# Aggregation by halves and the first layernorm of one group under the other's aggregation, in an eight-core graph network kernel

## The chip, the cores and the metric

The kernel runs on the 8 cores of one Trainium2 chip. Each core does 8 of the 64 batches by itself, with no exchange between cores. The time is that of the slowest core on the device, in microseconds (us), the median of several runs. A profiled execution gives a trace of every core; the rows here are those of its slowest core.

## The reference

```python
x = layernorm(x + L0(x, adj))     # edge attention over 256 edges, 4 heads, then @ W_out.T
x = layernorm(x + L1(x, adj))     # two graph products, then LSTM sweeps over windows
x = layernorm(x + L2(x, adj))     # (x + h) / 2, h of two graph convolutions
x = layernorm(x + L3(x, adj))     # causal attention with adj as an additive mask
# L0: Y = segment_sum(attn * Xv[:, dst], src);  return Y @ W_out.T
# L1: h = relu(adj @ (x @ Wg0 + bg0));  h = relu(adj @ (h @ Wg1 + bg1))
#     for p in 1..4: an LSTM over windows of p nodes, its last state written back
```

x is 64 x 128 nodes x 128 features, fp32; the layernorm has no scale or shift and an epsilon of 1e-5.

## The kernel before

A core's 8 batches are two groups of four (`G = 2`, `GRP = 4`); a group's tile is 128 x 512 (four batches side by side), one PSUM bank (`bank(g, k)` is bank k of group g). The program is written out by hand for each engine, in the order in which the engine is to work, with semaphores between engines; there is no scheduler. SyncE loads all inputs in the first 18 us.

The part around the change, in the order of each engine:

VectorE (`block.vector`): reciprocal of the softmax totals, `attT`, and for each group two products `wv` of 512 columns (L983), `wv_ok` once a group. Then the operands of the bias rows, which carry a fp32 value as a high and a low fp32r part (`one_rows`, `gate_bias`, `rb_lo`, `rb_rows`, `rs_hi`, `rs_lo`, `rs_rows`, `rs_plain`, L991 to L1009). Then `layernorms(0, ...)`: `moments_of` of group 0 and of group 1 (four bn_stats L1018, four bn_aggr L1021, `var_eps` L1026), and only then `normalise` of both groups (L1039, eight tiles `x1`).

TensorE (`block.tensor`): `residual_input(g)` puts x0 under the result in `bank(g, 1)` with a fp32 product by the identity (L522); aggregation by source node of a group when its whole `wv` is there (L552); projection by `wout` onto the residual (L408, `project`); nine products of `warm` that nobody reads (`KEEP_WARM`, L420); the rank-one bias products (L562, L568). Then four steps, each for group 0 and then for group 1: `x1` by adj, by `wg0`, `h1` by adj, by `wg1` (L579), every step followed by a 512-wide copy or relu of ScalarE (`evacuate`, L795; L803 for the last). Then the LSTM (`UNITS`, L589): gates of group 0, of group 1 and so on in turn, with ScalarE's tanh (L810, L819) and VectorE's products (L1058 to L1076).

GpSimd (POOL): the index work at the start; `inverse_roots(j)` (L377), a power of -0.5 for the first two layernorms; between them `spread_even_nodes` (L385 to L389).

ScalarE (`block.scalar`): the copies; for the last two layernorms `root_of` (Sqrt, L862), whose function is in another table set than Exp and Tanh, so that sets are loaded at L884, L888 and L893; VectorE's `inverse_root` takes the reciprocal (L1031). The last stretch is `keep_x2T`, `three_x2`, `relu_h1`, `keep_n2`, roots, `keep_x3T`, `keep_queries`, `exponentials`, `keep_pT`, `result`.

```python
for g in range(G):
    pe.wait_ge(S["wv_ok"], g + 1)
    for b in range(GRP):
        for c in range(EC):
            m = mm(tile(bank(g, 0), b), tile(wv[:, g, c, :], b), src_oh[:, c, :],
                   start=c == 0, stop=c == EC - 1)
    m.then_inc(S["y_mm"], 1)
```

Of the kernel before, what the change touches and what calls it, by code (L numbers as in the profile page):

```python
# [25 lines left out]
P = 128  # L26
# [7 lines left out]
KEEP_WARM = 9  # L34
# [11 lines left out]
def build(nc, B, E, HEADS, SKIPS, xt, xn, idx, w_q, early, late, lstm_w, lbias, row_bias, const, out):  # L46
# [16 lines left out]
    with ctx:  # L63
# [10 lines left out]
        def sb_early(name, shape, dt=F32):  # L74
# [6 lines left out]
        x0 = sb("x0", [P, B, P])  # L81
        idx_i = sb("idx_i", [P, E + 2 * EC], I32)
# [89 lines left out]
            for n, at in zip(later, places + [None] * len(later))]  # L172
# [7 lines left out]
        var_eps = sb("var_eps", [P, 4, G, GRP])  # L180
        mhalf = sb("mhalf", [P, GRP])
        rstd = sb("rstd", [P, 4, G, GRP])
        root = sb("root", [P, 2, G, GRP])
        shift = sb("shift", [P, G, GRP])
# [3 lines left out]
                 "ident_ok ones_ok iota_ok mask_ok heads_ok own_dve own_pool var_ok rstd_ok perm_ok onehot_ok "  # L188
                 "row_ok sorted_ok ends_ok src_ok logadj_ok log_mm logrow_ok picked_ok one_mm one_ok reset_ok apad_ok q_mm qhi_ok qlo_ok "
                 "z_mm z_ok l_ok v_mm vhi_ok v_ok logit_mm diff_ok exp_ok ext_mm ext_ok total_mm vd_mm wv_ok y_mm y_ok r1_mm "  # L190
                 "x1_ok ax1_mm ax1_ok h1_mm h1_ok ah1_mm ah1_ok h2_mm h2_ok rs_mm rs_ok rsrows_ok w3_mm w3_ok "
# [126 lines left out]
        def _(pool):  # L318
# [55 lines left out]
            def inverse_roots(j):  # L374
                for g in range(G):
                    pool.wait_ge(S["var_ok"], G * j + g + 1)
                    nc.gpsimd.tensor_tensor(rstd[:, j, g, :], var_eps[:, j, g, :], mhalf[:],  # L377
                                            ALU.pow).then_inc(S["rstd_ok"], 1)
# [14 lines left out]
            inverse_roots(0)  # L393
            for g in range(G):
                spread_even_nodes(g)
            inverse_roots(1)
# [3 lines left out]
        def _(pe):  # L400
# [144 lines left out]
            pe.wait_ge(S["s_x0"], 16)  # L545
            for g in range(G):
                residual_input(g)
            for g in range(G):
                pe.wait_ge(S["wv_ok"], g + 1)
                for b in range(GRP):  # L550
# [4 lines left out]
            for g in range(G):  # L555
                pe.wait_ge(S["y_ok"], g + 1)
                project(bank(g, 1), y_s[:, g, :], wout, start=False).then_inc(S["r1_mm"], 1)

            keep_warm(KEEP_WARM, bank(1, 2))
# [5 lines left out]

            for g in range(G):
                project(bank(g, 2), x1[:, g, :], adjT, ready="x1_ok", g=g).then_inc(S["ax1_mm"], 1)
                mm(bank(g, 1), rb_rows[:, 1, :], per_group_row(rs_plain[:]), start=True, stop=False,  # L568
                   skip_group_check=True)
            for g in range(G):  # L570
                pe.wait_ge(S["ax1_ok"], g + 1)
                project(bank(g, 3), ax1[:, g, :], wg0, start=False).then_inc(S["h1_mm"], 1)

            for g in range(G):
                pe.wait_ge(S["h1_ok"], g + 1)
                project(bank(g, 0), h1[:, g, :], adjT_plain).then_inc(S["ah1_mm"], 1)
            for g in range(G):
# [159 lines left out]
        def _(act):  # L737
# [5 lines left out]
            nc.scalar.preload_act_table_set("natural_log")  # L743
# [53 lines left out]
            evacuate(y_s, 0, "y_mm", "y_ok")  # L797
            evacuate(ax1, 2, "ax1_mm", "ax1_ok")
            evacuate(h1, 3, "h1_mm", "h1_ok", ACT.Relu)
            evacuate(ah1, 0, "ah1_mm", "ah1_ok")  # L800
            for g in range(G):
                act.wait_ge(S["h2_mm"], g + 1)
                activation(h_all[:, batches(g), :], by_batch(bank(g, 1)), ACT.Relu).then_inc(S["h2_ok"], 1)  # L803
# [18 lines left out]
            for unit in UNITS:  # L822
                gates(*unit)
                squash(*unit)

# [33 lines left out]
            def root_of(j, g):  # L859

                act.wait_ge(S["mv_ok"], G * (j - 2) + g + 1)
                activation(root[:, j - 2, g, :], moments[:, j, g, :, 1], ACT.Sqrt,  # L862
                           bias=ln_eps[:, j - 2:j - 1]).then_inc(S["root_ok"], 1)

            load_set = nc.scalar.preload_act_table_set

# [9 lines left out]
            keep_x2T(0)  # L876
            three_x2(0)
# [15 lines left out]
            load_set("sqrt_and_others")  # L893
            keep_pT(1)
            root_of(3, 0)
            result(0)
            root_of(3, 1)
# [4 lines left out]
        def _(dve):  # L902
# [49 lines left out]
            for n in range(2 * G):  # L952
# [20 lines left out]
            dve.wait_ge(S["total_mm"], 1)  # L973
            totals = ps[:, 4, 0:E].rearrange("p (c n) -> p c n", c=EC)[:, :, 0:GRP * G * HEADS]\
                .rearrange("p c (j r) -> p c j r", j=GRP)
            for g in range(G):
# [4 lines left out]
                for c in range(EC):  # L981
                    dve.wait_ge(S["vd_mm"], EC * g + c + 1)
                    m = v.tensor_tensor(wv[:, g, c, :].rearrange("p (h d) -> p h d", h=GH),  # L983
                                        bank(g, 2 + c).rearrange("p (h d) -> p h d", h=GH),
                                        attT[:, c, g, :].rearrange("p (h o) -> p h o", o=1)
                                        .broadcast_to([P, GH, DH]), ALU.mult)
                m.then_inc(S["wv_ok"], 1)


            dve.wait_ge(S["rbhi_ok"], 1)  # L990
            v.tensor_scalar(one_rows[:], ones[:], m_hi1, None, ALU.mult)  # L991

            dve.wait_ge(S["s_lb"], 16)
            done(v.tensor_tensor(gate_bias[:], lb[:, 0], lb[:, 1], ALU.add))
            v.tensor_scalar(gate_bias[:, :, 0:SLOT_G], gate_bias[:, :, 0:SLOT_G], 0.5, None,
                            ALU.mult).then_inc(S["bias_ok"], 1)
# [18 lines left out]
            def moments_of(j, g, src):  # L1015
# [6 lines left out]
                if j >= 2:  # L1022
                    m.then_inc(S["mv_ok"], 1)
                    return
                done(m)
                v.tensor_scalar(var_eps[:, j, g, :], moments[:, j, g, :, 1], LN_EPS, None,  # L1026
                                ALU.add).then_inc(S["var_ok"], 1)

            def inverse_root(j, g):
# [233 lines left out]
```

## Time and profile before

| | |
|---|---|
| median of 3 runs | 119.93 us (119.84 to 120.08) |
| the profiled execution | 120.21 us, span of its slowest core 118.3 us |
| spans of the 8 cores | 117.3 to 118.3 us |
| TensorE busy | 107.4 us (91%), 647 products' records |
| VectorE, ScalarE, POOL busy | 69.8 us (59%), 66.7 us (56%), 16.6 us (14%) |
| chain that ended last | TensorE 58%, VectorE 24%, ScalarE 12% |

The span runs from a core's first instruction to its last; the time of the execution is 1.9 us longer than the span. Shares are averages over the whole span: what holds a stretch must be read from that stretch. A fp32 product appears as two records of TensorE, a fp32r or bf16 one as one. TensorE's records are pipelined, so that one ends after the next has been issued.

### The profile page before, as it was taken

The page shows a single profiled execution, that of the slowest core. Times are in us where ns is not written, and L with a number is a line of the kernel's source. Part 1 is how long each engine was busy: PE and PEld are TensorE (multiplying, and loading weights), DVE is VectorE, ACT ScalarE, POOL GpSimd, SP SyncE. Part 2 cuts the span into 40 slices and gives each one's busy share as a digit, 9 for nine tenths or more (in the row PEclk, how much of TensorE's full clock was granted, in tenths as well). Part 3 has the DMA queues.
Part 4 walks back from the last instruction along what each step waited for, and adds up shares of the span by engine and source line. Part 5 has one row for each costly group of instructions (what it writes and reads, how often), then busy time and mean ns, then how long its engine had stood idle before and what let it go on. Part 6 is the DMA issues. An engine that isn't in the chain of part 4 may idle for free.

```text
span 118.3 us, 1823 instructions; the slowest of 8 cores (117.3 to 118.3 us)
## 1 busy us (share of the span) xinstructions
PE 107.4 (91%) x647; PEld 82.9 (70%) x647; DVE 69.8 (59%) x245; ACT 66.7 (56%) x166; POOL 16.6 (14%) x42
## 2 busy tenths in 40 slices
PE   6999989999899998999899989998899997999910
PEld 2398767795795456889899979986847853585700
DVE  0853984999900155263767475567972088679670
ACT  4047975040266797566768767864335363657671
POOL 6945400003300036100000000003030000000000
PEclk9999999999999999999999999999999999999996
DMA  4799970000000000000000000000000000000013
GB/s 80 181 313 301 326 252 0 0 3 0 0 6 0 0 3 0 0 0 0 0 6 0 0 0 0 0 6 0 3 0 0 0 0 0 0 6 0 0 51 126
DMA packets 2312, 4.91 MB, mean 42 GB/s; under 512 B 512, under 2 KB 896, under 8 KB 2304
## 3 DMA queue, kind: packets, MB, share of 16 engines
q1 hardware_dynamic: 2016, 4.74, 13.0%
q8 instruction: 5, 0.08, 0.3%
q10 hardware_dynamic: 288, 0.07, 0.3%
q14 instruction: 3, 0.02, 0.1%
HBM read 4.28 MB, written 0.52 MB: 41 GB/s over the span
## 4 chain that ended last, share of the span: by engine, by line
PE 58%; DVE 24%; ACT 12%; issue 2%; ACTq 0%; DVEq 0%
PE ps L589 20%; PE ps L408 10%; PE ps L420 4%; DVE stats L1018 4%; ACT gate_t L810 4%; DVE wv L983 2%; PE ps L700 2%; DVE moments L1021 2%; PE ps L467 2%; PE ps L680 2%; ACT tanh_c L819 2%; PE ps L429 2%; PE ps L611 2%; PE ps L651 2%; PE ps L579 2%
## 5 line engine op out<-in xcount | busy, mean ns | idle before, releaser
L810 ACT ACTIVATE gate_t<-ps,gate_bias 128x128 f32<-128x128 f32 (+3 forms) x72 | 25.3, 421 | 5.0 <-PE ps L589 4.5
L589 PE MATMUL ps<-hid,lw 128*128 128x128 f32 (+2 forms) x96 | 15.2, 307 | 0.5 <-DVE hid L1076 0.4
L589 PEld LDWEIGHTS ps<-hid,lw 128*128 128x128 f32 x96 | 13.4, 191 | 1.5 <-DVE hid L1076 1.1
L589 PE MATMUL ps<-h_all,lw 128*128 128x256 f32 (+1 forms) x40 | 11.9, 450 | 0.0
L377 POOL TENSOR_TENSOR rstd<-var_eps,mhalf 128x4 f32<-128x4 f32 x4 | 4.1, 1016 | 52.4 <-DVE var_eps L1026 52.4
L589 PEld LDWEIGHTS ps<-h_all,lw 128*128 128x128 f32 x40 | 7.5, 188 | 4.5 <-issue 3.3
L819 ACT ACTIVATE tanh_c<-gate_t 128x128 f32<-128x128 f32 (+2 forms) x18 | 6.2, 344 | 7.1 <-DVE gate_t L1066 6.2
L1058 DVE SCALAR_TENSOR_TENSOR gate_t<-gate_t 128x512 f32<-128x512 f32 (+3 forms) x8 | 3.7, 457 | 10.3 <-ACT gate_t L810 10.3
L420 PE MATMUL ps<-warm 128*128 128x512 bf16 x23 | 8.0, 511 | 1.1 <-DVE warm L912 1.1
L589 PE MATMUL ps<-h_quads,lw 128*128 128x128 f32 x60 | 7.9, 278 | 0.5 <-DVE h_quads L1076 0.5
L589 PEld LDWEIGHTS ps<-h_quads,lw 128*128 128x128 f32 x60 | 7.2, 192 | 0.9 <-DVE h_quads L1076 0.9
L589 PE MATMUL ps<-h_thirds,lw 128*128 128x168 f32 x44 | 7.2, 311 | 0.3 <-DVE h_thirds L1076 0.3
L1061 DVE SCALAR_TENSOR_TENSOR input_gated<-gate_t 128x128 f32<-128x128 f32 (+2 forms) x12 | 3.9, 326 | 5.6 <-ACT gate_t L810 5.6
L589 PEld LDWEIGHTS ps<-h_thirds,lw 128*128 128x128 f32 x44 | 6.7, 188 | 0.7 <-issue 0.6
L1076 DVE SCALAR_TENSOR_TENSOR hid<-gate_t,tanh_c 128x128 f32<-128x128 f32 (+2 forms) x12 | 3.9, 328 | 4.9 <-ACT tanh_c L819 4.9
L420 PEld LDWEIGHTS ps<-warm 128*128 128x128 bf16 x23 | 2.7, 122 | 5.3 <-issue 3.3
L1018 DVE BATCH_NORM_STATS2 stats<-ps 128x6 f32<-128x128 f32 x24 | 5.3, 285 | 1.3 <-PE ps L700 0.9
L1039 DVE TENSOR_SCALAR x<-ps,moments,rstd 128x128 f32<-128x128 f32 x16 | 5.4, 403 | 0.4 <-POOL rstd L377 0.4
L408 PE MATMUL ps<-we,x 128*128 128x128 f32 x32 | 4.8, 292 | 0.3 <-DVE x L1039 0.3
L408 PEld LDWEIGHTS ps<-we,x 128*128 128x128 f32 x32 | 4.4, 192 | 0.9 <-DVE x L1039 0.8
L408 PEld LDWEIGHTS ps<-wl,h1T 128*128 128x128 f32 x32 | 4.0, 191 | 1.0 <-issue 1.0
L856 ACT ACTIVATE p<-ps,nmax 128x128 f32<-128x128 f32 x8 | 2.8, 365 | 3.3 <-DVE nmax L1128 3.3
(198 smaller groups left out, 208.4 us busy)
## 6 DMA issues: line engine op xcount, KB each, us to landing
lw<-lstm_w SPq DMA_DIRECT2D x3, 512.0 KB, 10.5
wl<-late SPq DMA_DIRECT2D x1, 704.0 KB, 9.8
xT<-xt SPq DMA_DIRECT2D x2, 256.0 KB, 4.6
x<-xn SPq DMA_DIRECT2D x1, 512.0 KB, 6.9
out<-o_s SPq DMA_DIRECT2D x2, 256.0 KB, 2.1
we<-early SPq DMA_DIRECT2D x1, 256.0 KB, 4.8
lw<-lstm_w SPq DMA_DIRECT2D x1, 256.0 KB, 7.2
rb<-row_bias SPq DMA_DIRECT2D x1, 192.0 KB, 5.9
```

The lines of the kernel that those rows point to most:

```text
L377: nc.gpsimd.tensor_tensor(rstd[:, j, g, :], var_eps[:, j, g, :], mhalf[:], ALU.pow).then_inc(S["rstd_ok"], 1)
L408: m = mm(tile(dst, b), tile(src_s, b), w, start=start, stop=True, skip_group_check=not start)
L420: mm(at, warm[:], per_group_row(warm[:]), start=True, stop=True)
L589: m = mm(gate_at(k, g, q), lw[:, mat, q, :], h, start=opens and opens_bank(k, q), stop=True, skip_group_check=True)
L810: m = activation(gate_out(k, g, q), gate_at(k, g, q), ACT.Tanh, scale=0.5 if p == 1 else 0.25, bias=gate_bias[:, p - 1, q:q + 1])
L819: activation(tanh_of(k, g), cell_of(k, g), ACT.Tanh, scale=0.5).then_inc(S["l_tanh"], 1)
L856: activation(tile(p3[:, g, :], b), tile(bank(g, 2), b), ACT.Exp, bias=nmax[:, r:r + 1], accum_out=rowsum[:, r:r + 1]).then_inc(S["p_ok"], 1)
L1018: m = v.bn_stats(stats[:, j, g, b, :], src(b))
L1039: v.tensor_scalar(tile(dst, b), src(b), moments[:, j, g, b, 0:1], rstd[:, j, g, b:b + 1], ALU.subtract, ALU.mult).then_inc(S[ok], 1)
L1058: v.scalar_tensor_tensor(out=cell, in0=i, scalar=1.0, in1=gg, op0=ALU.add, op1=ALU.mult).then_inc(S["l_cell"], 1)
L1061: v.scalar_tensor_tensor(out=input_gated[:, g, 0:w], in0=i, scalar=1.0, in1=gg, op0=ALU.add, op1=ALU.mult)
L1076: return v.scalar_tensor_tensor(out=out, in0=one, scalar=1.0, in1=other, op0=ALU.add, op1=ALU.mult)
```

## The change

It changes the order and the division of the work from the attention's weighted values to the LSTM, and the way in which the inverse roots are computed.

- `wv` is made in halves of a group (two products of 256 columns each); TensorE aggregates by halves; the last half of group 1 comes after the projection of group 0. `y_s` of group 1 is copied in halves.
- x0 is split into `x0_hi` (ScalarE) and `x0_lo` (VectorE for group 0, POOL for group 1), and `residual_input` is two fp32r products in place of one fp32 product. `rs_hi` is made by ScalarE, `rb_lo` and `rs_lo` by POOL. `one_rows` and `gate_bias` move behind the first layernorm.
- `KEEP_WARM` is gone.
- VectorE does statistics and normalisation of group 0, then the statistics of group 1; ScalarE writes the `x1` tiles of group 1. The graph products alternate between groups; `second_weights(1)` stands behind the LSTM gates of group 0. Half of the copies and relus between the steps are VectorE's.
- Inverse roots are exp(-0.5 ln(v)) on ScalarE in a table set that holds both, but for that of x2 of group 0, which is POOL's as before. The loads at L884, L888 and L893 are gone; two new ones stand before the first and after the last gate.

```diff
@@ VectorE @@
+            dve.wait_ge(S["x0hi_ok"], 1)
+            v.tensor_tensor(x0_lo[:, batches(0), :], x0[:, batches(0), :], x0_hi[:, batches(0), :],
+                            ALU.subtract).then_inc(S["x0lo0_ok"], 1)
             for g in range(G):
...
-                for c in range(EC):
-                    dve.wait_ge(S["vd_mm"], EC * g + c + 1)
-                    m = v.tensor_tensor(wv[:, g, c, :].rearrange("p (h d) -> p h d", h=GH),
...
-                m.then_inc(S["wv_ok"], 1)
...
-            done(v.tensor_tensor(rb_lo[:], rb[:], rb_hi[:], ALU.subtract))
-            done(v.tensor_scalar(rb_lo[:], rb_lo[:], m_lo2, None, ALU.mult))
+                for half in range(2):
+                    for c in range(EC):
+                        dve.wait_ge(S["vd_mm"], EC * g + c + 1)
+                        m = v.tensor_tensor(wv[:, g, c, cols].rearrange("p (h d) -> p h d", d=DH),
...
+                    m.then_inc(S["wv_ok"], 1)
+            dve.wait_ge(S["rowlow_ok"], 1)
             v.scalar_tensor_tensor(out=rb_rows[:], in0=rb_hi[:], scalar=m_hi2, in1=rb_lo[:], op0=ALU.mult, op1=ALU.add)
-            dve.wait_ge(S["rs_ok"], 1)
-            done(v.tensor_copy(rs_hi[:], rs_s[:]))
-            done(v.tensor_tensor(rs_lo[:], rs_s[:], rs_hi[:], ALU.subtract))
-            done(v.tensor_scalar(rs_lo[:], rs_lo[:], m_lo1, None, ALU.mult))
...
-            layernorms(0, lambda g: bank(g, 1), "r1_mm", x1, "x1_ok")
+            dve.wait_ge(S["r1_mm"], 1)
+            moments_of(0, 0, tiles(bank(0, 1)))
+            dve.wait_ge(S["rstd_ok"], 1)
+            for b in range(GRP):
+                normalise_tile(0, 0, b, tiles(bank(0, 1)), x1[:, 0, :]).then_inc(S["x1_ok"], 1)
+            dve.wait_ge(S["r1_mm"], 2)
+            moments_of(0, 1, tiles(bank(1, 1)))
+            dve.wait_ge(S["rstd_ok"], 2)
+            minus_mean(0, 1, x1_shift[:]).then_inc(S["x1shift_ok"], 1)
+            dve.wait_ge(S["h1_mm"], 1)
+            v.tensor_scalar(h1[:, 0, :], bank(0, 3), 0.0, None, ALU.max).then_inc(S["h1v_ok"], 1)
+            dve.wait_ge(S["ax1_mm"], 2)
+            v.tensor_copy(ax1[:, 1, :], bank(1, 2)).then_inc(S["ax1v_ok"], 1)
...
+            dve.wait_ge(S["h2_mm"], 2)
+            v.tensor_scalar(h_all[:, batches(1), :], by_batch(bank(1, 1)), 0.0, None, ALU.max).then_inc(S["h2v_ok"], 1)
@@ TensorE @@
+            aggregate(0, 0)
+            aggregate(0, 1)
+            aggregate(1, 0)
+            pe.wait_ge(S["y_ok"], 1)
+            project_back(0, 0)
+            project_back(0, 1).then_inc(S["r1_mm"], 1)
+            pe.wait_ge(S["y_ok"], 2)
+            aggregate(1, 1)
+            project_back(1, 0)
+            pe.wait_ge(S["y_ok"], 3)
+            project_back(1, 1).then_inc(S["r1_mm"], 1)
-            keep_warm(KEEP_WARM, bank(1, 2))
...
+            first_spread(0)
+            first_weights(0)
+            first_spread(1)
+            second_spread(0)
+            first_weights(1)
+            second_weights(0)
+            second_spread(1)
...
                 if p == 1:
-                    pe.wait_ge(S["h2_ok"], g + 1)
+                    pe.wait_ge(S[("h2_ok", "h2v_ok")[g]], 1)
...
+                if (k, g) == UNITS[0]:
+                    second_weights(1)
@@ POOL @@
+            pool.wait_ge(S["x0hi_ok"], 2)
+            nc.gpsimd.tensor_tensor(x0_lo[:, batches(1), :], x0[:, batches(1), :], x0_hi[:, batches(1), :],
+                                    ALU.subtract).then_inc(S["x0lo1_ok"], 1)
+            pool.wait_ge(S["s_const"], 16)
+            pool.wait_ge(S["rbhi_ok"], 1)
+            done(nc.gpsimd.tensor_tensor(rb_lo[:], rb[:], rb_hi[:], ALU.subtract))
+            nc.gpsimd.tensor_scalar(rb_lo[:], rb_lo[:], m_lo2, None, ALU.mult)
+            done(nc.gpsimd.tensor_tensor(rs_lo[:], rs_s[:], rs_hi[:], ALU.subtract))
+            nc.gpsimd.tensor_scalar(rs_lo[:], rs_lo[:], m_lo1, None, ALU.mult).then_inc(S["rowlow_ok"], 1)
@@ ScalarE @@
-            nc.scalar.preload_act_table_set("exp_and_others")
+            load_set("natural_log_exp_and_others")
...
+            copy(ident_r[:], ident[:])
...
+            copy(rs_hi[:], ps[:, 4, 0:P]).then_inc(S["rs_ok"], 1)
+            for g in range(G):
+                copy(x0_hi[:, batches(g), :], x0[:, batches(g), :]).then_inc(S["x0hi_ok"], 1)
...
+            def inverse_root(j, g, n):
+                act.wait_ge(S["mv_ok"], G * j + g + 1)
+                activation(log_var[:, j, g, :], moments[:, j, g, :, 1], ACT.Ln,
+                           bias=ln_eps[:, 0:1] if j == 2 else ln_eps[:, 1:2]).then_inc(S["root_ok"], 1)
+                act.wait_ge(S["root_ok"], n)
+                activation(rstd[:, j, g, :], log_var[:, j, g, :], ACT.Exp, scale=-0.5).then_inc(S["rstd_ok"], 1)
+            inverse_root(0, 0, 1)
+            copy(ax1[:, 0, :], bank(0, 2)).then_inc(S["ax1_ok"], 1)
+            inverse_root(0, 1, 2)
+            act.wait_ge(S["x1shift_ok"], 1)
+            for b in range(GRP):
+                activation(tile(x1[:, 1, :], b), tile(bank(1, 1), b), ACT.Identity, bias=x1_shift[:, b:b + 1],
+                           scale=rstd[:, 0, 1, b:b + 1]).then_inc(S["x1s_ok"], 1)
+            copy(ah1[:, 0, :], bank(0, 0)).then_inc(S["ah1_ok"], 1)
+            activation(h1[:, 1, :], bank(1, 3), ACT.Relu).then_inc(S["h1_ok"], 1)
+            activation(h_all[:, batches(0), :], by_batch(bank(0, 1)), ACT.Relu).then_inc(S["h2_ok"], 1)
+            copy(ah1[:, 1, :], bank(1, 0)).then_inc(S["ah1_ok"], 1)
+            load_set("exp_and_others")
             for unit in UNITS:
                 gates(*unit)
                 squash(*unit)
+            load_set("natural_log_exp_and_others")
...
             keep_x2T(0)
+            inverse_root(1, 1, 3)
             three_x2(0)
...
-            load_set("sqrt_and_others")
-            root_of(2, 0)
+            inverse_root(2, 0, 4)
             keep_x3T(0)
-            root_of(2, 1)
-            load_set("exp_and_others")
+            inverse_root(2, 1, 5)
```

The waits of ScalarE's copies on TensorE are left out where they only name the product that is copied.

## Rows read from the trace of the kernel before

**Rows 1.** The page's slices: TensorE's granted clock, tenths, 40 equal slices.
```profile
PEclk9999999999999999999999999999999999999996
```

**Rows 2.** The chain of waits: start us, us, what.
```profile
1.11 5.30 PE ps L420 x12
...
20.28 1.29 DVE wv L983 x2
...
22.10 1.29 DVE wv L983 x2
...
24.82 0.62 DVE rb_rows L999
...
26.27 0.35 DVE rs_rows L1004
...
26.98 0.71 DVE stats L1018 x4
...
27.72 0.39 DVE moments L1021 x4
...
38.47 2.71 PE ps L589 x6
...
47.33 8.94 PE ps L589 x44
```

**Rows 3.** Timeline, 17 to 47 us: start, us, engine, line, operation, what.
```profile
19.94 1.88 PE L522 MATMUL ps<-x,ident 128*128 128x512 f32 x4
...
21.66 3.83 PE L552 MATMUL ps<-by_src,wv 128*128 128x128 f32 x32
...
27.18 2.11 PE L420 MATMUL ps<-warm 128*128 128x512 bf16 x9
...
31.28 0.48 PE L568 MATMUL ps<-rs_plain,rb_rows 128*128 128x512 f32 x1
...
31.56 0.60 ACT L795 ACTIVATE ax<-ps 128x512 f32<-128x512 f32 x1 [5.44 <-PE ps L408]
...
43.22 0.48 POOL L385 COPY h_thirds<-h_all 128x168 f32<-128x168 f32 x1 [12.41 <-DVE h_all L1076]
...
45.94 0.43 DVE L1058 SCALAR_TENSOR_TENSOR gate_t<-gate_t 128x256 f32<-128x256 f32 x1
45.97 0.75 POOL L385 COPY h_thirds<-h_all 128x168 f32<-128x168 f32 x1 [0.95 <-DVE h_all L1076]
```

**Rows 4.** Groups of instructions by form: count, busy us, mean ns, idle before.
```profile
L377 POOL TENSOR_TENSOR rstd<-var_eps,mhalf 128x4 f32<-128x4 f32 x4 | 4.1, 1016 | 52.4 <-DVE var_eps L1026 52.4
...
L819 ACT ACTIVATE tanh_c<-gate_t 128x128 f32<-128x128 f32 x8 | 2.5, 309 | 3.0 <-DVE gate_t L1066 2.8
...
L819 ACT ACTIVATE gate_t<-gate_t 128x512 f32<-128x512 f32 x2 | 1.3, 630 | 0.1
...
L369 POOL TENSOR_SCALAR reset<-step 128x255 f32<-128x255 f32 x1 | 0.9, 875 | 0.1
...
L371 POOL TENSOR_TENSOR log_pick<-log_row,dst_src 128x256 f32<-128x256 f32 x1 | 0.7, 730 | 1.0 <-ACT log_row L774 1.0
```

**Rows 5.** Timeline, 85 to 116 us.
```profile
85.98 0.69 DVE L1113 COPY ax<-ps 128x512 f32<-128x512 f32 x1
...
87.05 1.37 DVE L1039 TENSOR_SCALAR x<-ps,moments,rstd 128x128 f32<-128x128 f32 x4 [0.38 <-POOL rstd L377]
...
100.50 1.28 ACT L888 ACT_TABLE_LOAD   x1
...
101.14 1.10 PE L414 MATMUL ps<-ident,x 128*128 128x128 f32 x4
...
101.80 0.60 ACT L831 ACTIVATE q<-ps 128x512 f32<-128x512 f32 x1
...
112.57 1.50 ACT L870 ACTIVATE o_s<-ps,shift,rstd 128x128 f32<-128x128 f32 x4 [0.44 <-DVE shift L1163]
...
114.11 0.30 ACT L862 ACTIVATE root<-moments,ln_eps 128x4 f32<-128x4 f32 x1
```

More of the change, by code:

```diff
@@ L33 @@
 WARM_UP = 12
-KEEP_WARM = 9
 STRIP = 32
@@ L81, in build @@
         x0 = sb("x0", [P, B, P])
+        x0_hi, x0_lo = sb("x0_hi", [P, B, P], F32R), sb("x0_lo", [P, B, P], F32R)
+        ident_r = sb("ident_r", [P, P], F32R)
         idx_i = sb("idx_i", [P, E + 2 * EC], I32)
@@ L521, in residual_input @@
             def residual_input(g):
-                mm(bank(g, 1), ident[:], x0[:, g * GRP:(g + 1) * GRP, :].rearrange("p b n -> p (b n)"),
-                   start=True, stop=False, skip_group_check=True)
+                pe.wait_ge(S[("x0lo0_ok", "x0lo1_ok")[g]], 1)
+                for part in (x0_hi, x0_lo):
+                    mm(bank(g, 1), ident_r[:], part[:, batches(g), :].rearrange("p b n -> p (b n)"),
+                       start=part is x0_hi, stop=False, skip_group_check=True)
             pe.wait_ge(S["v_ok"], 1)
@@ L544, in _, with aggregate @@
             at_targets(1, 1)
[L545 to L550, printed above, removed]
+            residual_input(0)
+            residual_input(1)
+            def aggregate(g, half):
+                pe.wait_ge(S["wv_ok"], 2 * g + half + 1)
+                for b in (2 * half, 2 * half + 1):
                     for c in range(EC):
@@ L554, in _, with project_back @@
                 m.then_inc(S["y_mm"], 1)
-            for g in range(G):
-                pe.wait_ge(S["y_ok"], g + 1)
-                project(bank(g, 1), y_s[:, g, :], wout, start=False).then_inc(S["r1_mm"], 1)
-            keep_warm(KEEP_WARM, bank(1, 2))
+            def project_back(g, half):
+                for b in (2 * half, 2 * half + 1):
+                    m = mm(tile(bank(g, 1), b), tile(y_s[:, g, :], b), wout, start=False, stop=True,
+                           skip_group_check=True)
+                return m
+            aggregate(0, 0)
[9 more added lines that the diff above has]
+            project_back(1, 1).then_inc(S["r1_mm"], 1)
             pe.wait_ge(S["rsrows_ok"], 1)
@@ L857, in exponentials @@
                                accum_out=rowsum[:, r:r + 1]).then_inc(S["p_ok"], 1)
[L859 to L865, printed above, removed]
             def result(g):
@@ L1021, in moments_of @@
                     m = v.bn_aggr(moments[:, j, g, b, :], stats[:, j, g, b, :])
[L1022 to L1029, printed above, removed]
-                dve.wait_ge(S["root_ok"], G * (j - 2) + g + 1)
-                done(v.reciprocal(rstd[:, j, g, :], root[:, j - 2, g, :]))
+                m.then_inc(S["mv_ok"], 1)
@@ L1042, in layernorms, with minus_mean @@
-            def layernorms(j, at, ready, dst, ok):
-                for g in range(G):
-                    dve.wait_ge(S[ready], g + 1)
-                    moments_of(j, g, tiles(at(g)))
-                for g in range(G):
-                    normalise(j, g, tiles(at(g)), dst[:, g, :], ok)
-            layernorms(0, lambda g: bank(g, 1), "r1_mm", x1, "x1_ok")
+                    normalise_tile(j, g, b, src, dst).then_inc(S[ok], 1)
+            def minus_mean(j, g, out):
+                return v.scalar_tensor_tensor(out=out, in0=moments[:, j, g, :, 0], scalar=-1.0, in1=rstd[:, j, g, :],
+                                              op0=ALU.mult, op1=ALU.mult)
@@ L1105, in _ @@
                     moments_of(1, 0, tiles(bank(0, 2)))
+                    dve.wait_ge(S["mv_ok"], G + 1)
+                    v.tensor_scalar(var_eps[:], moments[:, 1, 0, :, 1], LN_EPS, None, ALU.add).then_inc(S["var_ok"], 1)
             def moments_when(j, g, src, ready):
@@ L1160, in shift_for_result @@
             def shift_for_result(g):
-                inverse_root(3, g)
-                v.scalar_tensor_tensor(out=shift[:, g, :], in0=moments[:, 3, g, :, 0], scalar=-1.0,
-                                       in1=rstd[:, 3, g, :], op0=ALU.mult, op1=ALU.mult).then_inc(S["shift_ok"], 1)
+                dve.wait_ge(S["rstd_ok"], 6 + g)
+                minus_mean(3, g, shift[:, g, :]).then_inc(S["shift_ok"], 1)
             def half_of_result(g):
```

95 lines of the change are left out of this document (48 added, 47 removed).

## The prediction, made before the changed kernel ran

> **What bounds the kernel now.** I read four views. First the slices of the page, for TensorE's clock: it is at its full level in every slice but the last [rows 1], so before this change no stretch but the end is slowed by it. Then the chain of waits, from the weighted values to the LSTM [rows 2]. The reader is to see whose time it is: from 20.28 to about 30 us every piece is VectorE's (two pairs of wv products, 1.29 us a pair; the rows of rb and rs from 23.39 to 26.98; two rounds of statistics), and from there to 41.2 nearly every piece is TensorE's. After that come ScalarE and VectorE with the first cells, and from 47.33 TensorE again with 8.94 us in one piece. Third the timeline of 17 to 34 us [rows 3]: between the end of the first projections and the first x1 tile TensorE does nine products of `warm` (27.18, 2.11 us) that nobody reads. Whatever makes the first layernorm earlier is therefore gain, until TensorE's own queue or a copy between two of its steps holds the rest. Last the timeline of the end [rows 5], where a root stands before x2, x3 and the result.
>
> **Units of the sum.** A 128x512 fp32 product occupies TensorE 0.86 us (L522, two products from 19.94 to 21.66), eight 128x128 aggregations 1.8 us (L552), hence 0.89 for four, a 128x512 fp32r product 0.24 (L568) [rows 3]. A reader starts 0.28 us after TensorE's last issue (L568 issues at 31.28, the copy of ax1 starts at 31.56 [rows 3]); TensorE starts 0.04 after a writer. A 512-wide ScalarE copy is 0.60 [rows 3], a VectorE one 0.69 [rows 5]. ScalarE's tanh from SBUF is 630 ns at 512 columns and 309 at 128 [rows 4], a slope of 0.84 ns, so an Exp on 128x4 is about 0.21 us; the Ln has a pointer for its bias as the root has, 0.30 [rows 5]. Ln, Exp and two handovers: 0.55. Bounds: 0.40 and 0.62.
>
> **Aggregation by halves.** No row shows a 256-wide wv product. From below it is half of 0.645, 0.32, since an instruction has a fixed part; from above it is the 0.43 of VectorE's 256-wide product of cells [rows 3], which is counted from start to end, where neighbours overlap. I take 0.38, in the middle: 20.28 + 2 x 0.38 = 21.04 for the first half, 21.80 the second, then reciprocal and att (0.53, from 21.57 to 22.10 [rows 2]), 23.09 and 23.85. VectorE ends 0.46 later than the 23.39 of now; TensorE starts 0.5 earlier. TensorE: quarters from 21.08 to 22.86, third 23.13 to 24.02, projection of group 0 24.02 to 24.91, fourth quarter to 25.80. Its r1 is visible at 25.19. The residual through x0_hi and x0_lo costs 4 x 0.24 in place of 1.72, so it is through near 20.9; the old form would end at 21.66 and hold the first half. ScalarE's new casts (x0_hi, rs_hi, ident_r) lie in its idle time before 23.1, y_s.
>
> **The rows of rb and rs.** VectorE keeps rb_rows 0.62 and the two rs operations 0.71 [rows 2]: 23.85 + 1.35 = 25.20, just when r1 of group 0 comes. The low parts go to POOL, behind x0_lo of group 1. POOL's 256-wide product takes 730 ns, its 255-wide tensor_scalar 875 [rows 4]; scaled by width: 1.46 + 1.10 + 1.32 + 0.37 + 0.44 = 4.7 us. It starts when x0_hi is whole, about 18.9 (exp at 17.1, two casts, two 512-wide copies), and so ends at 23.6, 0.2 ahead of need. Bounds: without its fixed part per instruction in the wide ones, 23.0; if it is slowed as the h_thirds copy is, 0.75 against 0.48 us [rows 3], 26.2. I take 23.6. VectorE's rb_rows queues behind this wait, and behind it all statistics. The Trainium skill (GPSIMD Engine Reference, Key points) says that GpSimd and VectorE contend when VectorE is in a two-port mode or reads two SBUF inputs. The wv products read one input from PSUM, and by that rule the sum stays as it is; with the rule against them the 26.2 would hold.
>
> **Layernorm of group 0 under group 1.** Statistics and moments 1.14 (26.98 to 28.11 [rows 2]): 26.34. ScalarE first takes the fourth y_s quarter (26.08 to 26.49), so Ln and Exp end at 27.04. POOL's power was 1.0 [rows 4]. Four x1 tiles by 0.33 (x2's four take 1.37 with the tail of the last [rows 5]) to 28.36; TensorE's last tile is issued by 28.62, against 31.28: 2.7 us ahead. Statistics of group 1 to 29.58, Ln and Exp 30.13, shift 0.20 (two small operations fill the 0.44 before the result, [rows 5]) 30.33. The tiles are now ScalarE's: the first 0.46, then 0.35 each (1.50 for four [rows 5]), to 31.84; TensorE is through at 32.10.
>
> **Graph products in turn.** Rank-one product 32.34; second spread of group 0 33.23; first weights of group 1 34.12; second weights of group 0 wait for a copy (33.23 + 0.28 + 0.60 + 0.04 = 34.15) to 35.01; second spread of group 1, after relu, 35.04 to 35.93; gates of group 0 from 35.93, now 38.4 [rows 2]: 2.5 us ahead. But ahead of the gates of group 1 stands its second product: gates 0 end 38.51, product 39.37, VectorE's relu 39.65 to 40.34, gates of group 1 at 40.38 with 0.97 us of stall. Now they begin at 40.93 (the six records end at 41.18 [rows 2], about 0.25 after the last issue). So of 2.5 us there remain 0.55. The new table load (1.28, [rows 5]) ends at 38.2; gates 0 then use ScalarE to 40.2, and the cell waits for VectorE's relu anyway: covered by 0.9 us. POOL's spreading only follows h. After this the order is the old one, and 47.33 becomes 46.8.
>
> **Roots by logarithm, end.** x2 of group 1: VectorE's copy of ax2 ends at 86.67 [rows 5]; the power that freed 87.05 began 1.02 before it and var_eps 0.2 before that, so the moments are there at 85.8 and rstd at 86.4. So x2 starts at 86.69 in place of 87.05; TensorE was waiting for its last tile: 0.35 gained. The load after the last squash lies in ScalarE's wait for the transposes of x2. x3 of group 0: Exp and its handover take the place of the reciprocal and its own, 0.23 against about 0.2: nothing. After the root of x3, group 1, ScalarE loaded a table at 100.50 and took the queries at 101.80 [rows 5]; the copy of x3T that they need was through at 100.1, so their product of 0.86 is visible at 101.26 and scores can follow at 101.9, or behind the transposes of group 1 (last issue 102.0 [rows 5]): 102.0 in place of 102.45. Next, queries of group 1 wait for VectorE's x3T (102.24 + 0.03 + 0.69 + 0.04 = 103.0 in place of 103.34): 0.34 remain. The other two loads stood in ScalarE's waits for TensorE: nothing. At the result, Exp for reciprocal: 0.04 lost. End: 0.35 + 0.34 - 0.04 = 0.65.
>
> **Sum.** 0.55 + 0.65 = 1.2 us. The profiled execution took 120.21, so 119.0 on its terms; the median is 0.28 lower, 119.93, and so the forecast is 118.75, say 118.8.
>
> **Rivals.** A. POOL's low rows come late. For: VectorE works all the while, and one POOL copy was slowed by half. Against: the 0.2 us ahead. At 1.25 times it ends at 24.8, 0.95 late one to one: 119.7. At 1.56 times it is 2.35 late and the kernel ends at 121.1, slower; it decides at 25.05, where the 1.2 us are gone. B. The clock falls. The nine warm products are gone, and between 28.6 and 32.1 TensorE has work for about half the time. At the start twelve of them take 5.30 us, 0.44 each, and the nine of 27.18 take 0.23 each [rows 2, 3]: the level of 1.2 GHz doubles a product. If it holds over the 3.5 us from 32.1 it costs 1.75 or more to 3.5: about 120.7 to 122. Against it: no gap above 1 us. C. Each table load holds ScalarE twice as long. The Trainium skill (ScalarE: Activation LUTs, What ACT_TABLE_LOAD costs) gives about 2.66 us for a switch with its drain. Here the load starts at 100.50, lasts 1.28, and the queries start at 101.80 [rows 5]; the trace does not bear the rule out. With a load twice as long the first cells start 0.4 later, since 0.9 of it is covered, and the x2T copy between nothing and 1.28 later, say 0.7: 119.9. D. The early part gives nothing, since gates of group 1 wait longer than I think: eight halves at 0.43 cost 0.4 and two pairs of Ln and Exp at 0.62 another 0.14. Then only the end gains: 119.3. E. More is gained: two pairs at 0.40 give 0.3, and halves at 0.32 give 0.25 before POOL's 23.6 stops them, 0.48 and more if POOL is at 23.0: 118.2 to 117.9.
>
> **Chances.** The forecast with its own range 118.3 to 119.1: 0.52. D 0.16. A 0.15 (0.07 of it under 119.69, 0.03 within 0.2%, 0.05 slower). B 0.07, C 0.04, E 0.06. The range 118.1 to 120.0 leaves out B, the slow part of A and half of E, 0.15. 0.2% is 0.24 us, about what a measurement of this kernel can tell from no change. Faster (under 119.69): 0.52 + 0.16 + 0.06 + 0.07 = 0.81. Within: C and 0.03 of A, 0.07. Slower: B and 0.05 of A, 0.12.
>
> **What the trace of the changed kernel would show.** Quarters of aggregation from 21.0; rb_rows on VectorE straight behind wv at 23.85 (if it idles there, A); first x1 tile near 27.1; gates of group 0 near 35.9 and those of group 1 near 40.4 after a stall of about 1 us behind relu; the clock at its full level through 40 us (if not, B); ScalarE's first gate right behind its table load (if a gap of a us follows, C); queries of x3 0.5 us earlier against the moments. Wrong most likely is the length of the handovers between 28.6 and 35, since six of them stand in a row.

## The result, and the profile after it

The changed kernel takes 119.70 us (median of 11 runs, 119.33 to 120.10) against 120.15 us for the kernel before, timed on the same chips: ratio 0.9951, 95% interval 0.9933 to 0.9969. By the ratio that is 0.59 us faster (the two medians lie 0.45 apart), where 1.2 us was forecast.

The profile's absolute times mislead here. On each core the first work of the chain waits for transfers, and that start differs by up to 1 us between the cores of one execution. So I count from points inside the program, each the start of one instruction, read in the timeline of every core: the first scan of the logits (a), VectorE's first reciprocal of the totals (b), its first `hid` product of the LSTM (c), its first statistics of group 0 behind the LSTM (d), and ScalarE's last o_s group (e). Before and after, a stretch is the same on all eight cores within 0.05 us. The forecast's column is the kernel before less what the prediction gave to the stretch; 26.65 is 27.18 less the 0.53 by which 47.33 becomes 46.8.

| stretch, us, mean of 8 cores | before | forecast | after |
|---|---|---|---|
| scan to reciprocal, a to b | 4.44 | 4.44 | 4.37 |
| reciprocal to first hid, b to c | 27.18 | 26.65 | 27.35 |
| hid to statistics behind the LSTM, c to d | 33.40 | 33.40 | 33.40 |
| statistics to last o_s, d to e | 34.60 | 33.95 | 33.94 |
| sum | 99.62 | 98.44 | 99.06 |

The reader is to see that nearly the whole gain lies in the last stretch, where it is 0.66 for a forecast of 0.65, and that the reordered part, for which 0.55 was forecast, became 0.17 longer. The sum says 0.56 faster, the runs 0.59.

The chain of waits of the changed kernel (start us, us, what), where it answers to [rows 2]:

```profile
19.36 0.37 DVE inv_total L1034
...
19.75 0.40 DVE attT L1035
...
20.18 0.77 DVE wv L1041 x2
...
25.02 0.90 DVE stats L1063 x4
...
25.95 0.39 DVE moments L1066 x4
...
36.21 2.65 PE ps L620 x6
38.87 0.87 PE ps L602 x2
...
39.76 0.70 DVE h_all L1101
...
43.25 1.14 DVE gate_t L1109
...
47.19 8.07 PE ps L620 x40
```

The first normalisation and the graph products are early as intended: the gates of group 0 start at 36.05. But then the chain runs through the second product of group 1 (L602), VectorE's relu of it (L1101) and only then the gates of group 1. At 47.19 the piece of TensorE begins that began at 47.33 [rows 2]; but this trace's reciprocal is 0.30 earlier (19.36 for 19.66), so against the reciprocal the piece begins 0.16 later. Two pieces are longer than any of their kind before: attT 0.40 and the 512-wide cell product 1.14.

The timeline of the changed kernel around these two:

```profile
18.75 1.34 POOL L377 TENSOR_TENSOR x_lo<-x,x_hi 128x512 fp32r<-128x512 f32 x1 [5.40 <-ACT x_hi L825]
...
19.75 0.39 DVE L1035 TENSOR_TENSOR attT<-ex_t,inv_total 128x32 f32<-128x32 f32 x1
...
21.18 1.25 POOL L382 TENSOR_SCALAR rb_lo<-rb_lo,cst 128x384 f32<-128x384 f32 x1
...
21.89 0.19 DVE L1035 TENSOR_TENSOR attT<-ex_t,inv_total 128x32 f32<-128x32 f32 x1
...
22.95 0.61 POOL L384 TENSOR_SCALAR rs_lo<-rs_lo,cst 128x128 f32<-128x128 f32 x1
...
23.59 0.62 DVE L1048 SCALAR_TENSOR_TENSOR rb_rows<-rb_hi,cst,rb_lo 128x384 fp32r<-128x384 f32 x1
...
28.60 0.48 PE L589 MATMUL ps<-rs_plain,rb_rows 128*128 128x512 f32 x1
...
36.05 2.81 PE L620 MATMUL ps<-h_all,lw 128*128 128x512 f32 x6
...
36.85 1.28 ACT L865 ACT_TABLE_LOAD   x1
...
38.15 1.84 ACT L872 ACTIVATE gate_t<-ps,gate_bias 128x512 f32<-128x512 f32 x3
...
40.51 5.77 PE L620 MATMUL ps<-h_all,lw 128*128 128x512 f32 x19 [0.79 <-DVE h_all L1101]
...
43.19 0.64 POOL L395 COPY h_quads<-h_all 128x256 f32<-128x256 f32 x1
...
43.25 1.13 DVE L1109 SCALAR_TENSOR_TENSOR gate_t<-gate_t 128x512 f32<-128x512 f32 x1 [0.81 <-ACT gate_t L872]
```

The first attT runs while POOL subtracts x0_hi (written x_hi in the trace), and takes 0.39; the second runs beside POOL's scaling of rb_lo, and takes 0.19. In the kernel before, POOL is idle from 13.57 to 28.39, and the first attT takes 0.19:

```profile
20.06 0.19 DVE L979 TENSOR_TENSOR attT<-ex_t,inv_total 128x32 f32<-128x32 f32 x1
...
28.39 1.04 POOL L377 TENSOR_TENSOR rstd<-var_eps,mhalf 128x4 f32<-128x4 f32 x1 [14.82 <-DVE var_eps L1026]
```

The cell product meets POOL's copy of h_quads. In the kernel before, the same two met at 43.65 and shared the price the other way round:

```profile
43.65 0.87 DVE L1058 SCALAR_TENSOR_TENSOR gate_t<-gate_t 128x512 f32<-128x512 f32 x1 [0.50 <-ACT gate_t L810]
...
43.91 1.11 POOL L389 COPY h_quads<-h_all 128x256 f32<-128x256 f32 x1
```

The clock of the changed kernel stays at its full level, 2.4 GHz, from 28 to 40 us on all eight cores. On its slowest core (windows: busy us of TensorE, its loads, VectorE, ScalarE, POOL; granted clock, DMA share, GB/s):

```profile
26.00:28.00 2.00, 1.99 (x13) 1.46 (x12) 1.40 (x8) 0.79 (x3) 0.00 (x0) 1.00 0.00 0
28.00:30.00 2.00, 1.56 (x11) 1.20 (x11) 1.47 (x9) 1.01 (x3) 0.00 (x0) 1.00 0.00 0
30.00:32.00 2.00, 1.86 (x14) 1.51 (x13) 0.85 (x2) 1.58 (x5) 0.00 (x0) 1.00 0.00 0
```

### The profile page after: what moved, and what is told of

Its sections match the earlier page's. It is cut to its first block, busy times and chain, and to the rows that moved or that the text cites. A ratio compares the mean times of both kernels' runs of the same rounds, so it can differ in the third digit from the quotient of the medians.

```text
span 117.4 us, 1817 instructions; the slowest of 8 cores (116.6 to 117.4 us)
## 1 busy us (share of the span) xinstructions
PE 105.2 (90%) x638; PEld 81.6 (69%) x638; DVE 69.6 (59%) x238; ACT 68.9 (59%) x181; POOL 17.9 (15%) x44
## 4 chain that ended last, share of the span: by engine, by line
PE 58%; DVE 17%; ACT 14%; DMA 5%; issue 2%; SPq 1%; ACTq 0%; DVEq 0%
PE ps L620 22%; PE ps L414 9%; DMA we<-early 5%; ACT gate_t L872 4%; DVE stats L1063 3%; PE ps L560 3%; PE ps L473 2%; PE ps L420 2%; ACT tanh_c L881 2%; PE ps L708 2%; PE ps L642 2%; PE ps L713 2%; ACT o_s L925 2%; PE ps L684 2%; PE ps L682 2%
## 5 line engine op out<-in xcount | busy, mean ns | idle before, releaser
L426 PE MATMUL ps<-warm 128*128 128x512 bf16 x14 | 5.5, 566 | 1.1 <-DVE warm L965 1.1
L402 POOL TENSOR_TENSOR rstd<-var_eps,mhalf 128x4 f32<-128x4 f32 x1 | 1.2, 1207 | 34.1 <-DVE var_eps L1158 34.1
L426 PEld LDWEIGHTS ps<-warm 128*128 128x128 bf16 x14 | 1.8, 138 | 4.4 <-issue 3.3
L1070 DVE TENSOR_SCALAR x<-ps,moments,rstd 128x128 f32<-128x128 f32 x12 | 4.1, 403 | 0.6 <-ACT rstd L847 0.6
```

The source lines that it names most:

```text
L426: mm(at, warm[:], per_group_row(warm[:]), start=True, stop=True)
L1070: return v.tensor_scalar(tile(dst, b), src(b), moments[:, j, g, b, 0:1], rstd[:, j, g, b:b + 1], ALU.subtract, ALU.mult)
```

## The experiments

The timelines of this section are those of core 0. Stretches are means of eight cores where nothing else is said.

### Each part alone

```diff
 # the end alone, on the kernel before
...
-            load_set("sqrt_and_others")
-            root_of(2, 0)
+            inverse_root(2, 0, 2)
             keep_x3T(0)
-            root_of(2, 1)
-            load_set("exp_and_others")
+            inverse_root(2, 1, 3)
...
```

The roots of the result and that of x2, group 1, are replaced in the same way, and the table load after the last gate is there too.

> The kernel before with the roots of the last two layernorms and of x2, group 1, by logarithm; nothing of the early part is changed. Theory 1 (the early part gained nothing, and all of the change is at the end): 0.6 to 0.7 us faster than before, ratio about 0.9945, and the stretch from the first reciprocal of the totals to the first hid product stays at 27.2 us. Theory 2 (the early part gained its 0.5 us and the end gave less than its 0.65): 0.1 to 0.3 us faster.

Ratio 0.9937 (0.9911 to 0.9963), 0.76 us faster; b to c 27.18 and d to e 33.95. The end alone gives all that the whole change gives, within what the two intervals can tell. Theory 2 is out: its 0.3 us would be a ratio of 0.9975, above the interval.

```diff
 # the early part alone, on the changed kernel
...
-            inverse_root(2, 0, 4)
+            load_set("sqrt_and_others")
+            root_of(2, 0)
             keep_x3T(0)
-            inverse_root(2, 1, 5)
+            root_of(2, 1)
+            load_set("exp_and_others")
...
```

> The changed kernel with the old roots, tables and reciprocals at the end; all of its early part. Theory 1: the stretch from the first reciprocal to the first hid product is 27.35 us, 0.15 more than before, and the time is the same as before or up to 0.3 us slower. Theory 2: 0.3 to 0.5 us faster than before.

Ratio 1.004 (1.002 to 1.006), 0.5 us slower; b to c 27.36, d to e 34.57. The sum of the stretches is 99.72, only 0.1 above before. It was run again:

> The changed early part with the old end once more. Its four stretches add up to 99.72 us, 0.1 more than before. If the time follows them the ratio is 1.000 to 1.002; if it is 1.004 again, 0.3 to 0.4 us lie outside these stretches.

1.0042 (1.0028 to 1.0056). So 0.4 us lie outside the stretches, and the trace has a place for a part of them: SyncE's wait for the last output. The waits of SyncE's queue in this kernel and in the kernel before:

```profile
SPq L317 <- DMA out<-o_s: 2.2, 1, 2.2
```
```profile
SPq L314 <- DMA out<-o_s: 1.8, 1, 1.8
```

From the last o_s to the end of the span four cores of this run have 3.9 to 4.0 us, and the kernel before 3.3 to 3.6. It is not the whole account: core 4, whose span of 118.7 us is as long as any, has 3.37 there, and its scan starts at 15.62, where the other cores have 14.1 to 15.1. Why the outputs take longer to land in this combination and not in the changed kernel (3.3 to 3.6) was not found, and where the rest of the 0.4 lies stays open.

### The second product of group 1 between two gates of group 0

```diff
                 for q in gates_of(k):
+                    if (k, g) == UNITS[0] and q == SLOT_G:
+                        second_weights(1)
                     m = mm(gate_at(k, g, q), lw[:, mat, q, :], h, start=opens and opens_bank(k, q), stop=True,
...
-                if (k, g) == UNITS[0]:
-                    second_weights(1)
```

> The changed kernel with the second weights' product of group 1 between the first and the second gate of group 0, in place of behind the third. Theory 1a (the early gain is lost in the wait of the gates of group 1 for that product and VectorE's relu behind it, 0.79 us of stall): gates of group 1 start 1.0 us earlier, the first hid product 0.6 to 0.8 us earlier, ratio to before about 0.989. Theory 1b (it is lost in the slow cell product beside POOL's copies and in ScalarE's chain of gates, and the stall is only waiting time of the same length): at most 0.2 us faster than the changed kernel, ratio about 0.994.

Ratio 0.9837 (0.9807 to 0.9867), 2.0 us faster than before and 1.3 faster than the changed kernel; b to c is 26.05, 1.30 less. Its timeline:

```profile
35.62 1.10 PE L622 MATMUL ps<-h_all,lw 128*128 128x512 f32 x2
...
36.55 1.03 PE L602 MATMUL ps<-ah,wl 128*128 128x512 f32 x2
...
37.42 7.61 PE L622 MATMUL ps<-h_all,lw 128*128 128x512 f32 x24
...
37.62 0.69 DVE L1101 TENSOR_SCALAR h_all<-ps 128x512 f32<-128x512 f32 x1 [4.49 <-PE ps L602]
...
41.77 0.87 DVE L1109 SCALAR_TENSOR_TENSOR gate_t<-gate_t 128x512 f32<-128x512 f32 x1 [0.49 <-ACT gate_t L872]
...
42.03 1.11 POOL L395 COPY h_quads<-h_all 128x256 f32<-128x256 f32 x1
```

The relu now runs while TensorE does the other two gates, and from 37.42 TensorE has no gap. The cell product of group 1 starts 1.04 us earlier against the reciprocal (22.85 in place of 23.89 behind it) and takes 0.87 in place of 1.14, which is the whole 1.30. Theory 1a holds, and by more than it said (1.30 for 0.6 to 0.8, ratio 0.984 for 0.989), since the collision fell on POOL's side again: its copy takes 1.11. The run shows what the stall costs against a better order. It does not explain the miss of the forecast, which had the stall in its sum. Repeated beside the kernel that has all three edits:

> The kernel with the product moved behind the first gate once more, for a comparison in the same call with the one that has all three edits. Its four stretches add up to 97.77 us from the scan to the last tile (before: 99.62), so the ratio should be 0.984 to 0.985.

0.9853 (0.9837 to 0.9869), median 118.51 us.

### POOL's spreading later

```diff
                 pool.wait_ge(S["l_h"], nth(0, g))
+                if g == 0:
+                    pool.wait_ge(S["l_cell"], nth(0, 1))
```

> The changed kernel with POOL's first spreading of even nodes held back until VectorE's cell product of group 1 is done. Theory 1b: that cell product takes 0.69 us and not 1.13, tanh of the cell then waits for the third gate only, and the first hid product is 0.3 us earlier, ratio to before about 0.9925. Theory 1a: the time stays within 0.1 us of the changed kernel, as the stall before the gates decides.

Ratio 0.9959 (0.9939 to 0.9980), b to c 27.31: 0.05 less where 0.3 was expected. The timeline shows that the price was not hidden but moved:

```profile
43.21 0.69 DVE L1111 SCALAR_TENSOR_TENSOR gate_t<-gate_t 128x512 f32<-128x512 f32 x1 [0.81 <-ACT gate_t L874]
...
44.60 0.76 DVE L1129 SCALAR_TENSOR_TENSOR h_all<-gate_t 128x512 f32<-128x512 f32 x1 [0.70 <-ACT gate_t L883]
44.75 1.11 POOL L397 COPY h_quads<-h_all 128x256 f32<-128x256 f32 x1
45.33 0.81 DVE L1111 SCALAR_TENSOR_TENSOR gate_t<-gate_t 128x256 f32<-128x256 f32 x1
```

The cell product takes 0.69, but the product of h_all takes 0.76 and the next step's cell 0.81 where it took 0.43 [rows 3]. Hence the next run, with both spreadings behind the first hid product:

```diff
-                pool.wait_ge(S["l_h"], nth(0, g))
+                pool.wait_ge(S["l_h"], nth(1, 0))
```

> The changed kernel with both of POOL's spreadings of even nodes held back until VectorE's first hid product, after which VectorE is idle for 2 us. Theory of the collision (each VectorE product with two SBUF inputs that runs while POOL copies pays for it, and in the run with the first spreading held back to the cell of group 1 the price was only moved to the next products): the cell product of group 1 takes 0.69 us, that of the next step 0.43, no product above it before the first hid; the stretch from the first reciprocal to the first hid product is 26.9 us in place of 27.36; ratio to before about 0.991. Rival (the price of the collision is hidden behind ScalarE's third gate and its tanh in any case): the stretch stays at 27.2 to 27.3 us.

b to c is 26.92, 0.43 less, as expected, and c to d 33.46, 0.06 more; ratio 0.9935 (0.9913 to 0.9957), where 0.991 was expected. Both products are at their lowest:

```profile
42.88 0.69 DVE L1109 SCALAR_TENSOR_TENSOR gate_t<-gate_t 128x512 f32<-128x512 f32 x1 [0.81 <-ACT gate_t L872]
...
45.00 0.43 DVE L1109 SCALAR_TENSOR_TENSOR gate_t<-gate_t 128x256 f32<-128x256 f32 x1
...
47.09 0.64 POOL L395 COPY h_quads<-h_all 128x256 f32<-128x256 f32 x1
...
48.38 0.64 POOL L395 COPY h_quads<-h_all 128x256 f32<-128x256 f32 x1
48.43 0.87 DVE L1112 SCALAR_TENSOR_TENSOR input_gated<-gate_t 128x256 f32<-128x256 f32 x1 [2.09 <-ACT gate_t L872]
```

The copy at 47.09 is alone and takes 0.64. Only the last copy meets VectorE again; I take that for the 0.06, which no run tested.

### POOL waits for attT

```diff
-            pool.wait_ge(S["x0hi_ok"], 2)
-            nc.gpsimd.tensor_tensor(x0_lo[:, batches(1), :], x0[:, batches(1), :], x0_hi[:, batches(1), :],
...
+            pool.wait_ge(S["rs_ok"], 1)
+            done(nc.gpsimd.tensor_tensor(rs_lo[:], rs_s[:], rs_hi[:], ALU.subtract))
+            nc.gpsimd.tensor_scalar(rs_lo[:], rs_lo[:], m_lo1, None, ALU.mult)
+            pool.wait_ge(S["rbhi_ok"], 1)
+            pool.wait_ge(S["att_ok"], 1)
+            done(nc.gpsimd.tensor_tensor(rb_lo[:], rb[:], rb_hi[:], ALU.subtract))
...
             aggregate(1, 1)
+            residual_input(1)
             project_back(1, 0)
```

> The changed kernel with POOL's work reordered: the low part of rs first, then a wait for the first attT product of VectorE, then the low part of rb and x0_lo of group 1; the residual product of group 1 moves behind the last aggregation. Theory of the collision: the first attT product takes 0.19 us as before in place of 0.38, the first aggregation starts 0.2 us earlier against the reciprocal, and the stretch from the first reciprocal to the first hid product is 27.15 to 27.2 us in place of 27.36. Rival (the early lateness is TensorE's and ScalarE's own, the attT product lies beside other work): the stretch stays at 27.3 to 27.4 us.

b to c is 27.15, 0.20 less than in the changed kernel; ratio 0.9963 (0.9945 to 0.9980), which does not tell the two kernels apart. The timeline:

```profile
19.97 0.19 DVE L1037 TENSOR_TENSOR attT<-ex_t,inv_total 128x32 f32<-128x32 f32 x1
...
20.31 0.99 POOL L382 TENSOR_TENSOR rb_lo<-rb,rb_hi 128x384 f32<-128x384 f32 x1 [0.68 <-DVE attT L1037]
...
22.61 1.27 POOL L385 TENSOR_TENSOR x_lo<-x,x_hi 128x512 fp32r<-128x512 f32 x1
...
23.47 0.83 DVE L1051 SCALAR_TENSOR_TENSOR rb_rows<-rb_hi,cst,rb_lo 128x384 fp32r<-128x384 f32 x1
```

attT is back at 0.19. The edit also moves a product of TensorE (`residual_input(1)`); the 0.20 is seen in attT itself. rb_rows, which has two inputs in SBUF, now meets POOL's subtraction and takes 0.83 in place of 0.62; that lies before TensorE's r1 is through.

### All three

> The changed kernel with all three: second weights' product of group 1 behind the first gate of group 0, the spreadings held back until the first hid product, POOL's order of the low parts with the wait for attT. If the three prices are additive, the stretch from the first reciprocal to the first hid product is 26.05 - 0.2 - 0.2 = 25.65 us (the cell product of group 1 is 0.87 in the run with the product moved alone, so less is left to gain there than the 0.44 of the changed kernel), and the ratio to before about 0.980. If they are not, it stays near 25.9 to 26.05.

> The kernel with all three edits once more. Its four stretches add up to 97.46 us. If the time follows them, it is 0.3 us (0.25%) faster than the kernel with the product moved alone, ratio 0.982; if what lies outside them (the start, the time outside the span) takes that back, the two are equal.

b to c is 25.67 us in both runs, c to d 33.47, the sum 97.47; the prices are additive (25.65 was expected). The ratio of 0.980 that was expected did not come. Ratios 0.9848 (0.9812 to 0.9884) and 0.9832 (0.9815 to 0.9849), medians 118.50 and 118.26 us, against 118.45 and 118.51 for the kernel with the product moved alone. The traces have this one 0.3 us ahead; the timed intervals overlap, so that it beats the moved product alone is shown by the traces only. In the later run it is 1.7% faster than before and 1.2% faster than the change.

### Without the warm products

```diff
-KEEP_WARM = 9
+KEEP_WARM = 0
```

> The kernel before without the nine products of warm between the first projections and the first x1 tile. If TensorE's clock falls over a gap of 2.9 us without work, the granted clock is at 1.2 GHz somewhere between 29 and 40 us and the stretch from the first reciprocal to the first hid product grows by 1 us or more. If it does not, the stretch stays at 27.18 us, the time is within 0.1% of before, and the warm products had no effect on it.

Ratio 1.0108 (1.0077 to 1.0140), 1.3 us slower. TensorE's gap before the first x1 tile, on core 0, and the windows of core 0 and of core 7:

```profile
29.93 1.86 PE L408 MATMUL ps<-we,x 128*128 128x128 f32 x8 [2.26 <-DVE x L1039]
```

```profile
28.00:30.00 2.00, 0.07 (x1) 0.07 (x1) 1.93 (x12) 0.00 (x0) 1.40 (x2) 1.00 0.00 0
30.00:32.00 2.00, 2.00 (x9) 1.88 (x10) 2.00 (x7) 0.17 (x1) 0.65 (x1) 0.65 0.00 0
32.00:34.00 2.00, 2.00 (x10) 1.98 (x9) 0.11 (x1) 0.46 (x2) 0.00 (x0) 0.50 0.00 0
34.00:36.00 2.00, 2.00 (x18) 1.96 (x18) 0.00 (x0) 1.16 (x2) 0.00 (x0) 1.00 0.00 0
```
```profile
28.00:30.00 2.00, 0.10 (x1) 0.11 (x1) 1.93 (x12) 0.00 (x0) 1.44 (x2) 1.00 0.00 0
30.00:32.00 2.00, 2.00 (x14) 1.90 (x15) 2.00 (x7) 0.60 (x1) 0.62 (x1) 1.00 0.00 0
```

The gap is 2.26 to 2.28 us on all eight cores. On seven of them TensorE's clock fell to 1.2 GHz (granted 0.50), and b to c grew to between 28.2 and 28.6; on core 7 it did not fall, and b to c is 27.18. What sets core 7 apart no run shows. TensorE gets 9 or 10 records done in 2 us in place of 14 to 18. So in the kernel before the nine products that nobody reads are worth 1.3 us. The changed order lacks them too, and its clock does not fall: its longest gap of TensorE there is 0.79 us.

## Why the prediction was wrong, point by point

The step that failed is the early part: "So of 2.5 us there remain 0.55", and behind it "After this the order is the old one". Two things in it were put at nothing, the price of POOL's work beside the first attT and the shift of the meeting with POOL's copies. Times below are counted from the first reciprocal (19.66 before, 19.36 after), since the start of the trace differs.

- **What bounds the kernel.** Right: the chain from the weighted values to the LSTM, and three waits at the end. The end alone gives its 0.65 in the stretches.
- **Aggregation by halves. Failed, 0.20.** The halves cost what was taken: the first pair 0.77 for 0.76. But the start of wv, 20.28, was copied from the trace before, in which POOL is idle and the first attT takes 0.19. The change itself puts POOL's subtraction beside that attT: 0.39, and wv starts 0.82 us behind the reciprocal in place of 0.62. TensorE's first quarter starts at 1.63 for 1.42. The run in which POOL waits shows it: 0.20.
- **The rows of rb and rs.** POOL is through at 23.56 and VectorE comes at 23.54, so rival A cost at most 0.05. The slack of 0.2 was gone all the same, since POOL started later against the reciprocal. Its five parts add up to the forecast 4.7 us by luck: 1.34, 1.02, 1.25, 0.46 and 0.61, where 1.46, 1.10, 1.32, 0.37 and 0.44 were taken.
- **Layernorm of group 0 under group 1.** TensorE has the last x1 tile out at 28.60, on the trace's own time as forecast. Against the reciprocal it is 9.24 for a forecast 8.96, so 0.28 late, of which 0.20 is attT. Statistics took 0.90 where the chain gave 0.71, the tiles 1.37 for 1.32; the fourth y_s copy (25.91) no longer stood ahead of the Ln and gave 0.14 back.
- **Graph products in turn.** The gates of group 0 start at 16.69, forecast 16.27, before 18.70. So 2.0 us ahead and not 2.5: 0.42 late, 0.20 of it attT and 0.22 from handovers and first instructions. These I took from the middle of a run, and no experiment tests them. From there to the gates of group 1 the sum held: 4.46 for 4.45. The gates of group 1 start at 21.15; forecast 20.72, before 21.27. Of the 0.55 that "there remain", 0.12 remained. The step was also read too kindly: the 2.5 us shrink to 0.55 through a stall of 0.97 that I took as given. The measured stall is 0.79 in the timeline, counted from the modelled end of the last record, and moving one product gives 1.30 us.
- **"After this the order is the old one." Failed, 0.27.** The order is old, the time at which POOL's copies meet VectorE is not: 1.14 in place of 0.87, and no collision at all would be 0.69. The run with POOL's copies held back gets the whole 0.43 between 1.13 and 0.69.
- Together: 0.20 + 0.22 + 0.27 = 0.69, against the 0.70 by which b to c missed its forecast (27.35 less 26.65). So 0.47 of it is VectorE meeting POOL.
- **Roots by logarithm, end.** Right in its sum, 0.66 for 0.65, but not in its parts, whose misses cancel. Counted from d, x2 gives 0.30 (forecast 0.35), x3 gives 0.09 (forecast nothing), the queries 0.30 (0.34), and the result costs 0.02 (0.04). The queries start 0.41 earlier against the second root of x3, where 0.54 was forecast: ScalarE is no longer behind a load, but waits for their product.
- **Rivals.** D, that only the end gains, gave 119.3 with a chance of 0.16. The measured ratio makes 119.93 into 119.34. Its value came true by luck, its mechanism did not: the halves took 0.77 a pair and not 0.86, Ln and Exp 0.56 and not 0.62, and VectorE's meetings with POOL were what was slow. B did not happen, and the run without warm products shows how near it was in the old order. Its price does not add up: 1.75 to 3.5 us on 118.75 gives 120.5 to 122.25, where 120.7 to 122 is written. It took the start's 0.44 us a product for the level of 1.2 GHz, but the granted clock reads 1.00 there; the run without warm products shows that level (0.50 granted). C: the first gate starts at 38.15, behind a load that ends at 38.13; a load costs its 1.28 us and nothing behind it.
- **The doubt that it named.** The handovers between 28.6 and 35 were called the likeliest error. They cost 0.14 of the 0.70, from 0.28 late to 0.42.
- **Range and chances.** 119.70 us lies within the range of 118.1 to 120.0, but outside the likeliest case's own range, and the size of the gain was forecast twice too large.

On the rule of the Trainium skill (GPSIMD Engine Reference, Key points) that the two engines contend when VectorE reads two SBUF inputs: the traces agree in all but one place. The VectorE instructions shown above as slowed (attT, the cell products, h_all, input_gated, rb_rows) read two inputs from SBUF. wv, with one of them in PSUM, was not: 0.42 each from start to end beside POOL, as much as the 256-wide subtraction of the softmax, `diff` (L965, 0.42 at 16.67), takes in the kernel before with POOL idle. The exception is the second attT, 0.19 beside POOL's scaling of rb_lo. The prediction applied the rule to wv alone and did not go through the other instructions on the chain.

## What to carry to other kernels

When two groups take turns, a wait that is left over at the end of the turn is not a given. Ask which work of the other group is long enough to cover it, and put the product that the wait depends on ahead of that work (here between two gates, 1.3 us). Work that is moved to GpSimd is not free: list the VectorE instructions with two SBUF inputs that will run beside it, and start GpSimd in VectorE's idle time. Measure stretches between two instructions on every core; here they repeat within 0.05 us where whole runs of one kernel scatter by 0.5 to 0.8. And count a forecast's steps from such a point too: on the trace's own time two steps looked right that were 0.28 and 0.26 late.

## What the runs showed of the hardware

A VectorE product of two SBUF inputs and a POOL copy, tensor by tensor in SBUF, do not run side by side at full speed: the 512-wide fp32 product is 0.69 us alone, 0.87 when POOL's copy was 1.11, and 1.14 when it was 0.64, which is what the copy takes alone (47.09 in the run with both spreadings late). In the meetings shown, all but one, the one that starts later pays. POOL's copy began 0.06 ahead of the slow cell product (43.19 and 43.25) and stayed at 0.64; in the kernel before the product began 0.26 ahead (43.65 and 43.91) and the copy paid 0.47. The product's own 0.18 there goes to the copy before, of h_thirds, which began 0.01 ahead of it and took its 0.33. It grows by the time for which both run, less about 0.14 us: 0.58 of overlap and 0.44 more for the slow cell product, 0.61 and 0.47 for the copy before, 0.34 and 0.20 for attT. For rb_rows it is 0.41 and 0.21. The second attT, inside POOL's scaling of rb_lo (21.18 to 22.43), grew by nothing, and no run says why.

A gap of 2.3 us in TensorE's work was followed by half its clock on seven of eight cores and not on the eighth. It was back at full level by 34 us on core 0 and by 36 us on all.
